# A compressed interaction network: chunks of four fields by 32 channels in place of two by 64

## The chip, the cores and the metric

The kernel runs on all 8 cores of one Trainium2 chip, each with 256 of the 2048 rows of the batch and no exchange between cores. The metric is the device time of one execution in microseconds (us), taken on the slowest core. A core has TensorE (PE, matrix products), VectorE (DVE), ScalarE (ACT), GpSimd (POOL) and SyncE (SP, which here only issues DMAs); each follows its own list of instructions in order, and semaphores tie the lists together.

## The reference, cut to what matters

```python
e = stack([tbl_f[ids[:, f]] for f in range(39)], axis=1)      # B x 39 x 16
h, outs = e, []
for i in range(3):                                            # 128 outputs a layer
    Wr = W[i].reshape(39, h.shape[1], 128)
    out = relu(einsum('bfd,bgd,fgs->bsd', e, h, Wr) + b[i][None, :, None])
    if i != 2:
        h, direct = out[:, :64], out[:, 64:]
    else:
        direct = out
    outs.append(direct)
z = sum(concatenate(outs, axis=1), axis=-1)                   # B x 256
y = relu(relu(concat([z, dense_ctx], 1) @ W_top1 + b1) @ W_top2 + b2) @ W_top3
```

All is float32. In layer 0 the second factor is `e` itself (39 fields), in layers 1 and 2 it is the 64 channels `h` of the layer before.

## The kernel before

Columns are (row, dimension) pairs: a tile has 32 rows, so 512 columns; the first and the last tile have half as many. There are 9 tiles, 0 to 8. A layer's sum over field pairs is a contraction: VectorE multiplies field data by `h` (products `z`, L590), TensorE contracts them with weights. For float32 accuracy most products are split in two: ScalarE rounds them (`z_hi`, L783), GpSimd or VectorE subtracts to get the rest (`z_lo`, L376), and TensorE takes three faster passes (L676 twice, L660 once); units of kind "full" go as one slow float32 pass (L687). `PLAN` says how many chunks each unit has and of which kind: "pool" (GpSimd makes the rest), "own" (VectorE makes it), "full".

A chunk is what one pass contracts: 128 partitions. In layers 1 and 2 it is two fields by 64 channels, 19 chunks, and one more ("lone", the 39th field) in which the two halves of the partitions hold the high and the low part of one field: 20 in all. So `x_wide` holds, for each chunk, a 512-column row of one field broadcast over partitions 0 to 63 and of another over 64 to 127, and `h` stands twice, in partitions 0 to 63 and 64 to 127 of a PSUM bank. `x_wide` has three places of 10 chunks; a tile needs two of them, so the second half of tile j can load only when the first half of layer 2 of tile j-1 is used. Layer 0 takes pairs of fields in 7 chunks of 117 partitions (`x_pairs`), multiplied with a copy of `x_base` in PSUM (`copy_x`, L774).

The embedding rows come in this way: GpSimd gathers them three tiles ahead (`gather`, L391, 128 rows of 64 bytes each, ten for a full tile), one gather behind each of its subtractions (the last of a tile's ten behind its last subtraction in layer 2); SP stores them to a DRAM array `x_rows` with columns in order (`store_fields`, L433), with the first 20 fields a second time behind the 39th ("wrap" rows, for the pairs); then SP loads base (`load_base`, L442), pairs (`load_pairs`, L448) and `x_wide` (L453, L458) from it.

The engines' order for tile j is layer 1 of j, layer 0 of j+1, layer 2 of j. When a layer is accumulated, `finish_layer` (L790) on ScalarE adds the bias, applies relu, writes `h` twice (64x512 each) and the other 64 channels to `direct01`. VectorE waits for the second copy before it goes on to the layer's products. At the start SP issues the ids, then all weights (L471 to L487, in pieces of 512 bytes), the biases, and then the stores of tile 0; VectorE adds W0 and its mirror (L541), ScalarE rounds all three layers' weights (L817), then copies the base of tile 0.

## Time and profile before

| | |
|---|---|
| time, three runs | median 435.94 us (433.95 to 436.21) |
| profiled execution | 438.32 us |
| its span, slowest core (core 1) | 436.8 us |
| spans of the eight cores | 418.8, 436.8, 424.2, 433.6, 421.7, 416.9, 409.6, 423.0 us |
| busy on core 1 | PE 334.7 (77%), DVE 281.1 (64%), ACT 181.8 (42%), POOL 259.2 (59%) |
| moved by DMA | 63.85 MB in 36088 packets, 20390 of them under 512 bytes |

A span runs from a core's first to its last instruction. Busy time counts what an engine executes, not its waits, nor the issue of DMAs. The chain of waits follows the end of the execution back, step by step, to what released it, and gives each engine or line its share of the span. The timeline lists instructions by start; a bracket gives the idle time ahead of one and what ended it. SPq is SP's queue of DMA issues: its times are how long SP needed to issue, not how long the transfer took.

### The profile page before, as it was taken

Reading aid. Unit: us, or ns where it says so; the run is one execution under the profiler, and the core shown is the slowest. Engines: PE = TensorE matmul, PEld = TensorE weight load, DVE = VectorE, ACT = ScalarE, POOL = GpSimd, SP = SyncE. Lnnn points to the kernel's source line nnn. Section 1 sums busy time; section 2 is a strip of 40 time slices with the busy share of each in tenths; the row PEclk is TensorE's granted clock in tenths of the full one; section 3 lists DMA queues with packets and bytes.
Section 4 is the critical chain, followed back from the end, with each engine's and each line's share of the span. In section 5 each row is a group of like instructions: output and inputs, shape, how many; then the busy total and the mean of one; then the engine's idle time right before and its main releaser. Section 6 shows DMA issues by size and latency. Waiting matters only on the chain.

```text
span 436.8 us, 4805 instructions; the slowest of 8 cores (409.6 to 436.8 us)
## 1 busy us (share of the span) xinstructions
PE 334.7 (77%) x1183; PEld 224.3 (51%) x1183; DVE 281.1 (64%) x301; ACT 181.8 (42%) x260; POOL 259.2 (59%) x181
## 2 busy tenths in 40 slices
PE   0004573299769935999699989949997999989997
PEld 0002463165545613565466555626665666656896
DVE  0220282376749807895879599929896899699430
ACT  0320051154426503563455358404852556374332
POOL 5871023277738914797569789917775476566330
PEclk9999557589689975999699999988999999999897
DMA  6814878997795999499969986997899489621000
GB/s 125 143 16 88 179 137 145 174 221 138 166 200 113 196 204 189 93 217 197 191 122 214 197 163 149 204 195 127 198 208 202 94 194 197 144 65 38 2 0 2
DMA packets 36088, 63.85 MB, mean 146 GB/s; under 512 B 20390, under 2 KB 29536, under 8 KB 33322
## 3 DMA queue, kind: packets, MB, share of 16 engines
q1 hardware_dynamic: 33501, 62.88, 70.3%
q0 software_dynamic: 2560, 0.66, 2.6%
q8 instruction: 11, 0.18, 0.2%
q14 instruction: 16, 0.13, 0.1%
HBM read 62.56 MB, written 0.97 MB: 145 GB/s over the span
## 4 chain that ended last, share of the span: by engine, by line
DMA 39%; PE 31%; SPq 14%; DVE 6%; issue 6%; ACT 3%; POOL 1%; DVEq 0%; ACTq 0%; POOLq 0%
DMA x_wide<-x_rows 24%; DMA x_rows<-embedding_rows 15%; PE bank L687 11%; PE bank L676 10%; PE bank L660 6%; DVE z_pool L590 3%; SPq L458 3%; SPq L487 3%; SPq L448 2%; DVE z_full L590 2%; SPq L433 2%; PE bank L710 2%; ACT z_hi_pool L783 1%; PE bank L722 1%; SPq L430 1%
## 5 line engine op out<-in xcount | busy, mean ns | idle before, releaser
L376 POOL TENSOR_TENSOR z_lo_pool<-z_pool,z_hi_pool 128x1024 fp32r<-128x1024 f32 (+2 forms) x87 | 171.4, 1980 | 87.2 <-ACT z_hi_pool L783 71.5
L783 ACT ACTIVATE z_hi_pool<-z_pool 128x1024 fp32r<-128x1024 f32 (+4 forms) x98 | 83.4, 860 | 139.0 <-DVE z_pool L590 135.6
L687 PE MATMUL bank<-z_full,w_full 128*128 128x512 f32 (+4 forms) x318 | 133.8, 557 | 0.0
L590 DVE TENSOR_TENSOR z_pool<-x_wide,bank 128x1024 f32<-128x1024 f32 (+2 forms) x90 | 84.0, 950 | 56.3 <-DMA x_wide<-x_rows 42.6
L676 PE MATMUL bank<-z_hi_pool,w_hi 128*128 128x512 f32 (+3 forms) x160 | 75.0, 473 | 40.5 <-ACT z_hi_pool L783 40.5
L391 POOL DMA_INDIRECT embedding_rows<-in_tables,table_row x80 | 76.8, 960 | 41.5 <-DVE z_lo_pool L376 25.7
L687 PEld LDWEIGHTS bank<-z_full,w_full 128*128 128x128 f32 (+2 forms) x318 | 61.5, 196 | 46.6 <-issue 41.4
L590 DVE TENSOR_TENSOR z_full<-x_wide,bank 128x1536 f32<-128x1536 f32 (+5 forms) x45 | 70.5, 1566 | 3.9 <-PE bank L687 3.9
L676 PE MATMUL bank<-z_hi_pool,w_lo 128*128 128x512 f32 (+3 forms) x160 | 62.8, 396 | 0.0
L676 PEld LDWEIGHTS bank<-z_hi_pool,w_hi 128*128 128x128 f32 (+1 forms) x160 | 32.5, 203 | 57.3 <-issue 52.6
L660 PE MATMUL bank<-z_lo_pool,w_hi 128*128 128x512 f32 (+3 forms) x160 | 58.8, 440 | 0.0
L783 ACT ACTIVATE z_hi_own<-z_own 128x1024 fp32r<-128x1024 f32 (+4 forms) x53 | 42.8, 807 | 22.8 <-DVE z_own L590 20.1
L376 DVE TENSOR_TENSOR z_lo_own<-z_own,z_hi_own 128x1024 fp32r<-128x1024 f32 (+4 forms) x44 | 44.4, 1009 | 1.3 <-ACT z_hi_own L783 1.0
L590 DVE TENSOR_TENSOR z_own<-x_wide,bank 128x1024 f32<-128x1024 f32 (+2 forms) x45 | 41.0, 911 | 5.5 <-ACT bank L790 5.5
L676 PE MATMUL bank<-z_hi_own,w_hi 128*128 128x512 f32 (+3 forms) x79 | 31.8, 406 | 12.4 <-ACT z_hi_own L783 12.3
L660 PEld LDWEIGHTS bank<-z_lo_pool,w_hi 128*128 128x128 f32 (+1 forms) x160 | 30.8, 198 | 14.3 <-issue 10.2
L676 PEld LDWEIGHTS bank<-z_hi_pool,w_lo 128*128 128x128 f32 (+1 forms) x160 | 33.1, 207 | 9.2 <-issue 4.8
L790 ACT ACTIVATE bank<-bank,b 64x512 f32<-64x512 f32 (+1 forms) x36 | 21.7, 602 | 35.2 <-PE bank L660 23.1
L740 PE MATMUL bank<-z_pool 117*128 117x256 f32 x10 | 4.6, 647 | 34.6 <-issue 34.6
L676 PE MATMUL bank<-z_hi_own,w_lo 128*128 128x512 f32 (+3 forms) x79 | 31.1, 397 | 0.0
L590 DVE TENSOR_TENSOR z_full<-x_pairs,bank 117x1536 f32<-117x1536 f32 (+2 forms) x11 | 15.4, 1407 | 22.4 <-DMA x_pairs<-x_rows 22.4
L376 POOL TENSOR_TENSOR z_hi_pool<-z_pool,z_hi_pool 64x512 fp32r<-64x512 f32 (+1 forms) x9 | 10.4, 1152 | 31.5 <-ACT z_hi_pool L783 31.5
(49 smaller groups left out, 225.0 us busy)
## 6 DMA issues: line engine op xcount, KB each, us to landing
x_wide<-x_rows SPq DMA_DIRECT2D x14, 1280.0 KB
x_wide<-x_rows SPq DMA_DIRECT2D x14, 1152.0 KB
x_pairs<-x_rows SPq DMA_DIRECT2D x21, 390.0 KB
x_pairs<-x_rows SPq DMA_DIRECT2D x21, 156.0 KB
x_wide<-x_rows SPq DMA_DIRECT2D x2, 1216.0 KB
...
```

What stands on the lines that cost most here:

```text
L376: eng.tensor_tensor(lo[r], z_of(kind, n)[r, m, cols], hi[r].bitcast(F32), ALU.subtract).then_inc(lo_made[kind], 1)
L391: pool.indirect_dma_start(out=rows[:, j % AHEAD, g * DIM:(g + 1) * DIM], out_offset=None, in_=t["tables"], in_offset=bass.IndirectOffsetOn ...
L433: sp.dma_start(dram(j, row, [[DIM, n], [GATHER_FIELDS[j] * COLS[j], gathers], [1, DIM]]), src).then_inc(x_stored[j % AHEAD], 16)
L448: sp.dma_start(chunks_of(x_pairs, j, c0, c1)[g * FIELDS:(g + 1) * FIELDS], window(j, shift(0, g), [[COLS[j], FIELDS]], c0, c1)).then_inc(d ...
L458: sp.dma_start(wide_of(j, c0, c1)[half * HALF:(half + 1) * HALF], window(j, half * PAIRED - 1, [[0, HALF]], c0, c1)).then_inc(done, 16)
L487: sp.dma_start(w_raw[layer][half * HALF:(half + 1) * HALF, c0:c1, :], bass.AP(src.tensor, (half * PAIRED + c0 - 1) * HALF * P, [[P, HALF], ...
L590: nc.vector.tensor_tensor(out, fields, by, ALU.mult).then_inc(made[kind], 1)
L660: ins = nc.tensor.matmul(acc[:, cols], w_of[r, w, :], z[r, c - c0, :], start=False, stop=(final and c == c1 - 1))
L676: nc.tensor.matmul(acc[:, cols], part[layer][r, w, :], z_hi[kind][r, n % HI_RING[kind], c - c0, cols], start=(c == 0 and part is w_hi), st ...
L687: ins = nc.tensor.matmul(acc[:, cols], w_of, z_full[r, n % FULL_RING, c - c0, cols], start=(c == 0), stop=(final and c == c1 - 1))
L783: nc.scalar.activation(z_hi[kind][r, n % HI_RING[kind], m, 0:COLS[j]], z_of(kind, n)[r, m, 0:COLS[j]], ACT.Copy).then_inc(hi_made[kind], 1)
L790: nc.scalar.activation(out, acc[part, cols], ACT.Relu, bias=bias[part, :]).then_inc(done, 1)
```

## The change

A chunk of layers 1 and 2 is now four fields by 32 channels. `x_wide` holds ten slots for a tile, each with four fields broadcast over 32 partitions each, and every slot serves two chunks: with channels 0 to 31 (part A, chunks 0 to 9) and with 32 to 63 (part B, chunks 10 to 19). The last slot has three fields, 96 partitions. `x_wide` has two places of a whole tile. The "lone" chunk is gone: each of the 20 chunks is a full one. `h` is written four times for each part, 32 partitions at a time, into a ring of three PSUM banks: a layer's finish has nine steps in place of three. Layer 1's part A is finished ahead of layer 2's roundings, the other steps of both layers go between the roundings of layer 2 (`LATE_FINISH`).

The weights lie by partition (contiguous for each one), and ScalarE issues them, the biases, and the wrap rows of tile 0. Later tiles' wrap rows are copied from DRAM to DRAM (`wrap_rows`). For tiles from 1 on, SP loads partitions 0 to 63 of `x_wide` and ScalarE partitions 64 to 127 (`load_high_wide`), for tile j+1 ahead of the second rounding of layer 1 of tile j. The loads of the top layers move to the start, into a place of their own; the top layers' first product runs output block by output block. The core of the diff:

```diff
-WIDE_RING = 3
+QUARTER = 32
+QUARTERS = P // QUARTER
+X_SLOTS = -(-FIELDS // QUARTERS)
+WIDE_CHUNKS = 2 * X_SLOTS
+WIDE_RING = 2
+H_RING = 3
...
+LATE_FINISH = ((("h2", 4),), (("h2", 5),), (("h2", 6), ("h2", 7)), (("h2", 8), ("h1", 0)),
+               (("h1", 1), ("h1", 2)), (("h1", 3), ("h1", 4), ("h1", 5)), (("h1", 6), ("h1", 7), ("h1", 8)))
...
+            def wrap_rows(j):
+
+                sp.dma_start(dram(j, FIELDS, [[1, WRAP * COLS[j]]]),
+                             dram(j, 0, [[1, WRAP * COLS[j]]])).then_inc(x_wrapped, 16)
...
+            def load_wide(j, t0, t1, done):
+
+                for q in range(QUARTERS if j == 0 else QUARTERS // 2):
+                    sp.dma_start(wide_of(j, t0, t1)[q * QUARTER:(q + 1) * QUARTER],
+                                 window(j, q * X_SLOTS, [[0, QUARTER]], t0, t1)).then_inc(done, 16)
...
             for j in range(LAST):
+                if j + 2 < TILES:
+                    store_fields(j + 2)
                 wait_z_made(sp, j, 0)
-                wait_stored(j + 1)
                 load_base(j + 1)
+                sp.wait_ge(x_wrapped, 16 * (j + 1))
                 load_pairs(j + 1)
-                if j > 1:
-                    wait_first_half_used(sp, j - 1)
-                    load_half(j, 1)
-                if j:
-                    wait_z_made(sp, j - 1, 2)
-                load_half(j + 1, 0)
                 if j == 0:
                     wait_weights(sp, (1, 2))
-                    load_half(1, 1)
+                else:
+                    wait_z_made(sp, j - 1, 2)
+                load_wide(j + 1, 0, X_SLOTS, wide_loaded[(j + 1) % WIDE_RING])
                 if j + 2 < TILES:
-                    store_fields(j + 2)
+                    wait_stored(j + 2)
+                    wrap_rows(j + 2)
...
+            def finish(j, layer, step):
+
+                acc, bias, done = (acc0, b0, out0) if layer == 0 else (acc1, b1, out1)
...
+                part, q = divmod(step, QUARTERS)
+                h = h_bank[h_place(j, ((H1_A, H1_B), (H2_A, H2_B))[layer][part])]
+                src = slice(part * QUARTER, (part + 1) * QUARTER)
+                nc.scalar.activation(h[q * QUARTER:(q + 1) * QUARTER, cols], acc[src, cols], ACT.Relu,
+                                     bias=bias[src, :]).then_inc(done, 1)
...
+            def load_high_wide(j):
+
+                if j == 1:
+                    wait_weights(act, (1, 2))
+                else:
+                    wait_z_made(act, j - 2, 2)
+                act.wait_ge(x_wrapped, 16 * j)
+                for q in range(QUARTERS // 2, QUARTERS):
+                    act.dma_start(wide_of(j, 0, X_SLOTS)[q * QUARTER:(q + 1) * QUARTER],
+                                  window(j, q * X_SLOTS, [[0, QUARTER]], 0, X_SLOTS)
+                                  ).then_inc(wide_loaded[j % WIDE_RING], 16)
...
+                    if j and i == 1 and j < LAST:
+                        load_high_wide(j + 1)
...
-                finish1(j)
+                if j == 0:
+                    load_high_wide(1)
+                for step in range(QUARTERS):
+                    finish(j, 1, step)
                 for i, u in enumerate(split_units(2)):
-                    if i == FINISH0_AT and j < LAST:
-                        finish0(j + 1)
...
                     round_z(j, 2, u)
+                    for what, step in LATE_FINISH[i]:
+                        if what == "h2":
+                            finish(j, 1, step)
+                        elif j < LAST:
+                            finish(j + 1, 0, step)
```

SP in a steady tile of the kernel before: stores of a later tile (L433), then base and pairs of the next one (L442, L448), the second half of this tile's `x_wide` and the first half of the next one's (L458, L453).

```order
L433 DMA x_rows<-embedding_rows 128x5x16 [waits rows_gathered1]
L433 DMA x_rows<-embedding_rows 128x9x16
L433 DMA x_rows<-embedding_rows 96x16
L442 DMA x_base<-x_rows 39x512 [waits full_products_made,x_stored1]
L442 DMA x_base<-x_rows 39x512 x2
L448 DMA x_pairs<-x_rows 39x1024 x3
L448 DMA x_pairs<-x_rows 39x2560 x3
L458 DMA x_wide<-x_rows 64x5120 [waits full_products_made]
L458 DMA x_wide<-x_rows 64x5120
L453 DMA x_wide<-x_rows 128x512 [waits pool_products_made]
L458 DMA x_wide<-x_rows 64x4608 x2
```

The same engine in a steady tile of the changed kernel: L395 is the store, L446 base, L452 pairs, L458 `x_wide`, L441 the copy of wrap rows.

```order
L395 DMA x_rows<-embedding_rows 128x9x16 [waits rows_gathered0]
L395 DMA x_rows<-embedding_rows 96x16
L446 DMA x_base<-x_rows 39x512 [waits full_products_made]
L446 DMA x_base<-x_rows 39x512 x2
L452 DMA x_pairs<-x_rows 39x1024 [waits x_wrapped]
L452 DMA x_pairs<-x_rows 39x1024 x2
L452 DMA x_pairs<-x_rows 39x2560 x3
L458 DMA x_wide<-x_rows 32x5120 [waits pool_products_made]
L458 DMA x_wide<-x_rows 32x5120
L441 DMA x_rows<-x_rows 16x640 [waits x_stored0]
```

The store of tile j+2 still stands ahead of base and pairs in the list, but these are now those of tile j+1, which are used before it; two loads of 32 partitions are left on SP.

ScalarE from the end of layer 1 to the middle of layer 2 in the kernel before: L790 finishes a layer, L783 rounds products.

```order
L790 ACTIVATE bank<-bank,b 64x512 [waits pool_products_used,pool_products_made]
L790 ACTIVATE bank<-bank,b 64x512
L790 ACTIVATE direct<-bank,b 64x512
L783 ACTIVATE z_hi_pool<-z_pool 128x512 [waits pool_products_made,pool_products_used]
L783 ACTIVATE z_hi_pool<-z_pool 128x1024 [waits pool_products_made,pool_products_used] x2
L783 ACTIVATE z_hi_own<-z_own 128x512 [waits own_products_made,own_products_used]
L790 ACTIVATE bank<-bank,b 64x512 [waits own_products_used,pool_products_made,tower_sums0]
L790 ACTIVATE bank<-bank,b 64x512
L790 ACTIVATE direct<-bank,b 64x512
```

The same place in the changed kernel, where L774 writes 32 partitions of `h`, L764 the direct half, and L753 rounds.

```order
L774 ACTIVATE bank<-bank,b 32x512 [waits pool_products_used]
L774 ACTIVATE bank<-bank,b 32x512 x3
L753 ACTIVATE z_hi_pool<-z_pool 128x512 [waits pool_products_made,pool_products_used]
L774 ACTIVATE bank<-bank,b 32x512
L753 ACTIVATE z_hi_pool<-z_pool 128x1024 [waits pool_products_made,pool_products_used]
L774 ACTIVATE bank<-bank,b 32x512
L753 ACTIVATE z_hi_pool<-z_pool 128x1024 [waits pool_products_made,pool_products_used]
L774 ACTIVATE bank<-bank,b 32x512 x2
L753 ACTIVATE z_hi_own<-z_own 128x512 [waits own_products_made,own_products_used]
L764 ACTIVATE direct<-bank,b 64x512 [waits tower_sums0]
L774 ACTIVATE bank<-bank,b 32x512 [waits own_products_used]
```

Four copies of layer 1 now stand ahead of the first rounding of layer 2, and the rest between its roundings.

ScalarE at the start of layer 1 in the changed kernel, with its loads of `x_wide` (L791).

```order
L753 ACTIVATE z_hi_own<-z_own 128x512 [waits own_products_made,own_products_used]
L791 DMA x_wide<-x_rows 32x5120 [waits pool_products_made,x_wrapped]
L791 DMA x_wide<-x_rows 32x5120
L753 ACTIVATE z_hi_pool<-z_pool 128x1024 [waits pool_products_made,pool_products_used] x2
L753 ACTIVATE z_hi_own<-z_own 128x1024 [waits own_products_made,own_products_used]
L781 ACTIVATE direct<-bank,b 128x512 [waits pool_products_used,tower_sums1]
```

These two issues stand between the first and the second rounding of the layer.

SP at the start of the kernel before: weights (L471 to L487) and biases (L495), then the stores of tile 0.

```order
L468 DMA ids_and_starts<-in_ids_and_starts 128x160
L471 DMA z_pool<-in_W 117x7x128 [waits pad_zero]
L475 DMA z_pool<-in_W_mirror 39x128 x2
L476 DMA z_pool<-in_W_mirror 117x6x128
L483 DMA x_wide<-in_W 128x1x128
L487 DMA x_wide<-in_W 64x19x128 x2
L483 DMA x_wide<-in_W 128x1x128
L487 DMA x_wide<-in_W 64x9x128 x2
L495 DMA b<-in_b 128x1 x3
L433 DMA x_rows<-embedding_rows 128x2x16 [waits first_rows_gathered0,first_rows_gathered1]
L433 DMA x_rows<-embedding_rows 64x16 [waits first_rows_gathered2]
```

SP at the start of the changed kernel.

```order
L475 DMA ids_and_starts<-in_ids_and_starts 128x160
L395 DMA x_rows<-embedding_rows 128x4x16 [waits first_rows_gathered0,first_rows_gathered1,first_rows_gathered2,first_rows_gathered3]
L395 DMA x_rows<-embedding_rows 112x16 [waits first_rows_gathered4]
L446 DMA x_base<-x_rows 39x256 [waits x_stored0]
L446 DMA x_base<-x_rows 39x256 x2
L452 DMA x_pairs<-x_rows 39x512 x3
L452 DMA x_pairs<-x_rows 39x1280 x3
L458 DMA x_wide<-x_rows 32x1280 x4
```

The stores of tile 0 now follow the ids at once.

## Rows read from the trace of the kernel before

**Rows 1.** The page: head, busy time (us, share, instructions) and the chain of waits.

```profile
span 436.8 us, 4805 instructions; the slowest of 8 cores (409.6 to 436.8 us)
...
PE 334.7 (77%) x1183; PEld 224.3 (51%) x1183; DVE 281.1 (64%) x301; ACT 181.8 (42%) x260; POOL 259.2 (59%) x181
...
DMA 39%; PE 31%; SPq 14%; DVE 6%; issue 6%; ACT 3%; POOL 1%; DVEq 0%; ACTq 0%; POOLq 0%
DMA x_wide<-x_rows 24%; DMA x_rows<-embedding_rows 15%; PE bank L687 11%; PE bank L676 10%; PE bank L660 6%; DVE z_pool L590 3%; SPq L458 3%; SPq L487 3%; SPq L448 2%; DVE z_full L590 2%; SPq L433 2%; PE bank L710 2%; ACT z_hi_pool L783 1%; PE bank L722 1%; SPq L430 1%
```

**Rows 2.** Stretches of core 1: us, busy PE, PEld, DVE, ACT, POOL, clock, DMA share, GB/s.

```profile
167.00:209.00 42.00, 37.62 (x121) 23.74 (x121) 33.29 (x31) 20.70 (x25) 32.57 (x21) 0.93 0.87 176
...
292.00:333.00 41.00, 37.84 (x121) 23.89 (x121) 33.99 (x32) 20.59 (x25) 27.73 (x16) 0.92 0.89 182
```

**Rows 3.** Waits of core 1: total us, times, longest.

```profile
DVE z_pool L590 <- DMA x_wide<-x_rows: 42.6, 6, 15.2
```

**Rows 4.** VectorE on core 1: start, us, line, tile, count, [idle before, releaser].

```profile
45.62 0.69 DVE L590 TENSOR_TENSOR z_full<-x_pairs,bank 117x512 f32<-117x512 f32 x1 [19.46 <-DMA x_pairs<-x_rows]
...
73.75 1.22 DVE L590 TENSOR_TENSOR z_pool<-x_pairs,bank 117x1024 f32<-117x1024 f32 x1 [6.66 <-DMA x_pairs<-x_rows]
83.95 1.23 DVE L590 TENSOR_TENSOR z_own<-x_pairs,bank 117x1024 f32<-117x1024 f32 x1 [8.98 <-DMA x_pairs<-x_rows]
...
109.31 1.82 DVE L590 TENSOR_TENSOR z_pool<-x_wide,bank 128x1024 f32<-128x1024 f32 x2 [3.49 <-DMA x_wide<-x_rows]
...
166.66 1.82 DVE L590 TENSOR_TENSOR z_pool<-x_wide,bank 128x1024 f32<-128x1024 f32 x2 [15.20 <-DMA x_wide<-x_rows]
...
209.17 1.82 DVE L590 TENSOR_TENSOR z_pool<-x_wide,bank 128x1024 f32<-128x1024 f32 x2 [6.86 <-DMA x_wide<-x_rows]
...
332.64 1.82 DVE L590 TENSOR_TENSOR z_pool<-x_wide,bank 128x1024 f32<-128x1024 f32 x2 [4.32 <-DMA x_wide<-x_rows]
...
339.43 1.21 DVE L590 TENSOR_TENSOR z_pool<-x_pairs,bank 117x1024 f32<-117x1024 f32 x1
...
347.16 1.82 DVE L590 TENSOR_TENSOR z_pool<-x_wide,bank 128x512 f32<-128x512 f32 x2 [1.99 <-ACT bank L790]
...
368.45 1.82 DVE L590 TENSOR_TENSOR z_pool<-x_wide,bank 128x1024 f32<-128x1024 f32 x2
```

**Rows 5.** TensorE on core 1 by form: count, busy us, mean ns.

```profile
L676 PE MATMUL bank<-z_hi_own,w_lo 128*128 128x512 f32 x49 | 20.2, 411 | 0.0
```

**Rows 6.** ScalarE on core 1 by form.

```profile
L790 ACT ACTIVATE bank<-bank,b 64x512 f32<-64x512 f32 x28 | 18.2, 650 | 20.0 <-PE bank L660 19.5
```

**Rows 7.** SP on core 1: DMA issues (start, us of all of them, line, count).

```profile
22.82 13.93 SPq L433 DMA_DIRECT2D x_rows<-embedding_rows  x4
...
71.69 31.30 SPq L433 DMA_DIRECT2D x_rows<-embedding_rows  x3
...
194.80 1.07 SPq L458 DMA_DIRECT2D x_wide<-x_rows  x2
209.76 5.38 SPq L433 DMA_DIRECT2D x_rows<-embedding_rows  x3
222.22 1.24 SPq L442 DMA_DIRECT2D x_base<-x_rows  x3
223.50 2.74 SPq L448 DMA_DIRECT2D x_pairs<-x_rows  x6
```

**Rows 8.** GpSimd on core 1: the fifth gather, and a tile's last.

```profile
9.64 0.94 POOL L391 DMA_INDIRECT embedding_rows<-in_tables,table_row  x1 [0.27 <-issue]
...
198.41 0.96 POOL L391 DMA_INDIRECT embedding_rows<-in_tables,table_row  x1 [0.16 <-issue]
```

**Rows 9.** VectorE on core 6: its first product of layer 0.

```profile
30.41 0.69 DVE L590 TENSOR_TENSOR z_full<-x_pairs,bank 117x512 f32<-117x512 f32 x1 [5.14 <-DMA x_pairs<-x_rows]
```

**Rows 10.** SP on core 6: the stores of tile 0.

```profile
19.81 2.18 SPq L433 DMA_DIRECT2D x_rows<-embedding_rows  x4
```

More of the change, by code:

```diff
@@ L188, in contractions, with h_place @@
     return order + [("lo", o) for o in owed]
-def lone(layer, u):
-    return layer > 0 and u == 0
-def wide_loads(c0, c1):
-    return (c0 == 0) + 2 * (c1 > 1)
-def wide_place(j, c):
-    return 2 * j - 1 + (c >= HALF_CHUNKS and j < LAST) if j else 0
-def wide_loads_up_to(n):
-    return sum(2 + i % 2 for i in range(1, n + 1) if i % WIDE_RING == n % WIDE_RING)
+def h_place(j, which):
+    return (5 * j + which) % H_RING
 def lo_on_vector(j, layer, u):
@@ L230 @@
 LATER_GATHERS = [0] + GATHERS[1:]
-STORES = [len(store_parts(j)) for j in range(TILES)]
+STORES = [len(store_parts(j)) + (0 if j else len(wrap_parts(j))) for j in range(TILES)]
 def build(nc, t):
@@ L246, in build @@
         x_pairs = sb("x_pairs", [PAIR_ROWS, PAIR_CHUNKS * TILE])
-        x_wide = sb("x_wide", [P, WIDE_RING, HALF_CHUNKS * TILE])
+        x_wide = sb("x_wide", [P, WIDE_RING, X_SLOTS * TILE])
+        top = sb("top", [P, X_SLOTS * TILE])
         z_full = sb("z_full", [P, FULL_RING, UNIT["full"], TILE])
@@ L309, in build @@
         biases_loaded = sem("biases_loaded")
+        x_wrapped = sem("x_wrapped")
         base_loaded = sem("x_base_loaded")
@@ L383, in wait_weights, with dram, window, wait_first_gathers @@
                 eng.wait_ge(w_lo_made[l], len(split_units(l)))
+        def dram(j, row, pattern):
+            return bass.AP(x_rows.tensor, X_ROWS * DIM * FIRST_ROW[j] + row * COLS[j], pattern)
+        def window(j, row, lead, c0, c1):
+            return dram(j, row + c0, [*lead, [1, (c1 - c0) * COLS[j]]])
+        def wait_first_gathers(eng, part):
+            _, g, gathers, _ = part
+            for i in range(g, g + gathers):
+                eng.wait_ge(first_gathered[i], 16)
+        def store_part(eng, j, part):
+            row, g, gathers, fields = part
+            n = fields * TILE_ROWS[j]
+            src = rows[0:n, j % AHEAD, g * DIM:(g + gathers) * DIM].rearrange("p (f d) -> p f d", d=DIM)
+            return eng.dma_start(dram(j, row, [[DIM, n], [GATHER_FIELDS[j] * COLS[j], gathers], [1, DIM]]), src)
         @block.gpsimd
@@ L670, in with_hi @@
                         r, w = operands(c)
-                        if lone(layer, u):
-                            nc.tensor.matmul(acc[:, cols], w_hi[layer][HALF:P, w, :],
-                                             z_hi[kind][HALF:P, n % HI_RING[kind], 0, cols], start=True, stop=False)
-                            continue
                         for part in (w_hi, w_lo):
@@ L890, with by_partition, wide_weights @@
     W0 = given["L0_rec_W0"]
+    def by_partition(chunks):
+        return np.ascontiguousarray(chunks.transpose(1, 0, 2)).reshape(chunks.shape[1], -1)
+    def wide_weights(W):
+        W = W.reshape(FIELDS, HALF, P)
+        f = np.minimum(np.arange(QUARTERS)[None, :] * X_SLOTS + np.arange(X_SLOTS)[:, None], FIELDS - 1)
+        halves = [W[f, part * QUARTER:(part + 1) * QUARTER].reshape(X_SLOTS, P, P) for part in range(2)]
+        return by_partition(np.concatenate(halves, axis=0))
     tables = [given[f"tbl_{i}"] for i in range(FIELDS)]
```

297 lines of the change are left out of this document (131 added, 166 removed).

## The prediction

> **What bounds the kernel now.** I read the page first. Its head gives the slowest core's span, 436.8 us [rows 1]; the profiled execution took 438.32 us, so 1.5 us lie around the span, and it is 2.4 us above the median of the runs shown, 435.94. TensorE is busy 77% and ScalarE 42%, but in the chain of waits DMA holds 39% and the loads of `x_wide` alone 24% [rows 1]: the end is set by transfers, with TensorE close behind. The table by stretches shows the same for one steady tile: the 16 DMA engines 0.87 to 0.89 busy at 176 to 182 GB/s, TensorE 37.6 to 37.8 us of some 41 to 42 [rows 2]. The waits name what is late: VectorE waited 42.6 us in six times for `x_wide` [rows 3]. VectorE's timeline shows where: each time at the first product of the second half of layer 1 (chunk 10), after 3.49, 15.20, 6.86 and at tile 6 4.32 us; tile 7 has no such wait [rows 4]. I call that product the mark of a tile. From mark to mark: 57.35 us from tile 1 to 2, 165.98 for the four tiles from 2 to 6 (41.5 each), 35.8 from 6 to 7 where nothing is late, and 104.2 from the mark of tile 6 to the end (436.8 - 332.64); the first mark stands at 109.31 [rows 4]. 109.31 + 57.35 + 165.98 + 104.16 = 436.8.
>
> **The bytes.** A full tile loads 20 chunks of 128x512 words (5.24 MB), pairs of 1.64 MB and base of 0.23 MB: 7.1 MB, in 41.5 us 171 GB/s, just what the stretches show. With four fields by 32 channels a chunk's field data serve two chunks: 10 slots, 2.62 MB, so 4.5 MB a tile. At 182 GB/s that is 24.7 us of a 40 us tile: DMA stops being a bound by volume. What is left is order and latency.
>
> **A tile without waits for `x_wide`.** I start from 35.8 us, the distance that tile 6 to 7 shows [rows 4]. Three things are added. The chunk of one field is gone, and its extra product with it: one full matmul more in layers 1 and 2, 0.41 us each at most by the matmul's mean [rows 5], whose records overlap; 0.5 in all. ScalarE must write four copies of 32 partitions before layer 2 can start, where it wrote two of 64: a copy takes 0.65 us [rows 6], and since the price of 64 partitions is the nearest row I use it for 32 (bounds 0.3 and 0.65): 1.3 us. VectorE already waits 1.99 us there, on ScalarE [rows 4], so this is on its path. The other six copies of a tile and two DMA issues (1.07 us for two on SP [rows 7]; ScalarE's own price for one isn't in the trace: 0 to 2 us, I take SP's) stand among the roundings, in a ScalarE that has room on the whole (42%), but each delays the next rounding: 0 to 2.6 us, I take 0.9. 35.8 + 0.5 + 1.3 + 0.9 = 38.5 us, with bounds 36.2 and 40.3.
>
> **What is late next.** SP's order changes too. Before, base and pairs of the next tile (222.22 and 223.50) are issued long ahead of their use, behind a store that had been issued 12 us earlier [rows 7]. Now the store of tile j+2 stands at the head of the turn, and base and pairs of j+1 behind it. That store waits for the tile's last gather, which GpSimd issues behind its last subtraction of layer 2: 198.41 + 0.96, that is 32.7 us after the mark at 166.66 [rows 4, 8]. Before, the store went out only at 209.76, 10.4 us later, since the 2.36 MB of `x_wide` issued until 195.87 (two loads of 64x4608 words) were in front of the gather, and the product that waited for them began at 209.17 [rows 4, 7]: gathers and loads share what the DMA engines can move. In the changed kernel ScalarE issues the upper half of `x_wide` (1.31 MB) at the second product of layer 1, again just ahead of that last gather. 1.31 MB at 182 GB/s are 7.2 us, so I let the gather land between 3.5 and 9 us after its issue, and take 6: 38.7 after the mark. Two store issues (1.8 each, as 5.38 for three [rows 7]) lead to 42.3; the issues of base and pairs (1.24 and 2.74 [rows 7]) run beside their own transfers, whose 1.87 MB need 10.3 us at 182 GB/s: the second part of the pairs lands near 52 (46 to 56). Layer 0's first product comes 6.8 us after the next mark (339.43 against 332.64 [rows 4]), its second part 1.1 later: 38.5 + 7.9 = 46.4. So the pairs are 5.6 us late; the idle 1.99 of VectorE ahead of layer 2, grown by the 1.3 of the two further copies, takes 3.3 of it [rows 4], and TensorE has layer 0's start to do meanwhile (some 1 us of the first two chunks). I charge 1.5 us, in bounds of 0 and 5: **a steady tile of 40 us** against 41.5.
>
> The Trainium skill's page "DMA: Bandwidth & Descriptors", section "Issuing engines are not separate DMA queues", says that transfers started by several engines run on the same 16 DMA engines and interleave, and that issuing from a second one saves only sequencer time. No row here shows an issue by ScalarE; the late gather of [rows 7, 8] agrees that queues are shared. By the rule the split itself is worth only SP's 1.07 us a tile, and the pairs lose bandwidth to ScalarE's half as I have it above; it stands behind the second rival.
>
> **The start.** VectorE's first product of layer 0 waits 19.46 us for pairs and begins at 45.62 on core 1, at 30.41 on core 6 [rows 4, 9]. SP issues all weights first, so the stores of tile 0 begin at 22.82 and 19.81, though the last of their gathers was issued by 10.6 [rows 7, 8, 10]; they then take 13.93 us on core 1 and 2.18 on core 6 [rows 7, 10], a difference whose cause the trace doesn't show. ScalarE takes the weights off SP, so the stores can go at 13 to 14: six us earlier on core 6. Against this stand the rounding of both weights ahead of the copy of the base, which must await 2.6 MB, and nine finishing steps of tile 0 in place of three (the six more below 0.65 each [rows 6]). First product: 25 to 28 where SP is quick, 34 where it is slow; I take 30. From there to the first mark core 1 needed 63.7 us, of which 6.66, 8.98 and 3.49 were waits for pairs and `x_wide` [rows 4]; without them 44.6, and 2.5 for the added copies: first mark at 77 (73 to 86).
>
> **The sum.** 77 to the first mark; five distances of 40 to tile 6's mark, 200, where 57.35 + 165.98 stood; then 104.2, with 40 for the 35.8 of tile 6 to 7 (+4.2) and 1.3 for two further copies ahead of the last tile's layer 2: 109.7. That is 386.7, and 1.5 around the span: **388 us**. Moved wrap rows (a copy within DRAM in place of one 64-byte-piece store) and the top layers' loads at the start cost nothing in it: both have a tile's time until they are used.
>
> **Rivals.** (1) *Nothing is late.* The gather lands in 3.5 us, pairs in time: tiles of 38 to 38.5. For it: DMA has fallen to 60%. Against: the order of SP above. 74 + 5 x 38.3 + 104.2 + 2.5 + 1.3 + 1.5 = 375. (2) *Pairs late by 3 us and more*, because pairs share the engines with ScalarE's half and SP is held by the store: 42 to 42.5 a tile, no gain in the steady part, all of it from the start and from tile 1 to 2. For it: 10.4 us from gather to store now. 80 + 5 x 42.2 + 104.2 + 6.4 + 1.3 + 1.5 = 404. (3) *Slower: ScalarE blocked in its DMA issue.* An issue into a full queue stops the engine: SP stood 31.30 us in three stores at 71.69 [rows 7]. SP can afford it; behind ScalarE's issue stand all roundings, so TensorE would stop as well. It costs what the queue lacks: 388 + 6 x 8 = 436, so it decides from 8 us a tile. With 10 it is 448. Against: when ScalarE issues, the last loads were issued a whole tile before and 4.5 MB are through in 25 us, so the queue should be empty. (4) *The split and the fewer bytes give nothing*, as TensorE at 37.7 of 41 were the true bound [rows 2] at a granted clock of 0.92: 434 to 438. Against: 15.20 us of idle in one place, and 35.8 where nothing is late.
>
> **How the numbers follow.** Forecast 0.5 (381 to 397), rival 1 0.2, rival 2 0.25, rival 3 0.03, rival 4 0.02. The range of 373 to 407 leaves out rivals 3 and 4 and the outer edges of the first two, about 0.15. This kernel can tell 0.5% from no change: faster 0.95, same 0.02, slower 0.03.
>
> **What would show it.** Right: no wait of VectorE for `x_wide` in steady tiles; distances of mark to mark near 40; a wait for pairs or base of 1 to 3 us in layer 0 of each tile; the first mark before 86; DMA share near 0.6; ScalarE's busy time larger by about 65 us (108 copies more). Wrong: waits behind ScalarE's DMA issue, `x_wide` still awaited, a first mark near 100, or tiles above 43 us.

## The result, and the profile after

The changed kernel took 446.28 us (median of four runs, 444.43 to 447.68) against 434.94 for the kernel before on the same chip (433.74 to 436.21): a ratio of 1.025, interval 1.019 to 1.031. It is slower by 2.5%; I had forecast 388 us. Times here are medians of all runs of a kernel; a ratio and its interval leave out the runs in which the cores of one die (0 to 3 or 4 to 7) were slowed, and are missing where too few are left. The profiled execution took 447.12 us, 1.5 of it outside the span. The page of after answers [rows 1]; its lines are the head, the busy times, and the chain of waits by engine and by line:

```profile
span 445.6 us, 4964 instructions; the slowest of 8 cores (429.6 to 445.6 us)
...
PE 345.7 (78%) x1201; PEld 225.5 (51%) x1201; DVE 283.4 (64%) x299; ACT 243.9 (55%) x368; POOL 259.6 (58%) x181
...
DMA 29%; PE 19%; ACT 17%; issue 16%; SPq 10%; DVE 7%; POOL 1%; ACTq 1%; DVEq 0%; POOLq 0%
DMA x_pairs<-x_rows 20%; DMA embedding_rows<-in_tables,table_row 9%; PE bank L654 8%; ACT bank L774 7%; PE bank L643 6%; ACT z_hi_pool L753 5%; DVE z_pool L568 4%; SPq L452 4%; ACT z_hi_own L753 3%; PE bank L631 3%; SPq L446 2%; DVE z_own L568 2%; SPq L395 2%; SPq L458 2%; PE bank L690 1%
```

The bytes did fall, from 63.85 MB to 42.88, and ScalarE's busy time rose by 62 us where I had expected 65. But the share of `x_wide` in the chain (24% in [rows 1]) has gone to `x_pairs` (20%) and to the gathers (9%); neither transfer is among the entries listed there. Core 3's waits (total us, times, longest), to be set beside [rows 3], no longer name `x_wide`:

```profile
DVE z_own L568 <- DMA x_pairs<-x_rows: 48.1, 7, 9.3
...
ACT bank L744 <- DMA x_base<-x_rows: 19.4, 6, 3.6
```

VectorE on core 3 over two marks (start, us, line, tile, count, [idle before, releaser]), as [rows 4] shows them for before:

```profile
136.40 1.81 DVE L568 TENSOR_TENSOR z_pool<-x_wide,bank 128x1024 f32<-128x1024 f32 x2
...
155.16 1.23 DVE L568 TENSOR_TENSOR z_own<-x_pairs,bank 117x1024 f32<-117x1024 f32 x1 [7.68 <-DMA x_pairs<-x_rows]
...
160.26 1.82 DVE L568 TENSOR_TENSOR z_pool<-x_wide,bank 128x512 f32<-128x512 f32 x2 [0.49 <-ACT bank L774]
...
184.99 1.81 DVE L568 TENSOR_TENSOR z_pool<-x_wide,bank 128x1024 f32<-128x1024 f32 x2
...
202.72 1.23 DVE L568 TENSOR_TENSOR z_own<-x_pairs,bank 117x1024 f32<-117x1024 f32 x1 [6.70 <-DMA x_pairs<-x_rows]
```

The mark of tile 2 stands at 136.40, that of tile 3 at 184.99. Between them VectorE waits 7.68 us for the second part of the pairs, and 6.70 one turn later. The marks of core 3 are 84.57, 136.40, 184.99, 232.49, 280.03, 326.57 and 374.57. Against [rows 4]:

| stretch | before, core 1 | forecast | after, core 3 | after less forecast |
|---|---|---|---|---|
| to the mark of tile 1 | 109.3 | 77 | 84.6 | +7.6 |
| tile 1 to 2 | 57.4 | 40 | 51.8 | +11.8 |
| tile 2 to 6 | 166.0 | 160 | 190.2 | +30.2 |
| tile 6 to the end | 104.2 | 109.7 | 119.0 | +9.3 |
| span | 436.8 | 386.7 | 445.6 | +58.9 |

A steady tile takes 47.5 us, where 41.5 were to be beaten and 40 were forecast.

**One turn of a closed chain.** I follow the tile from one awaited product of the pairs (155.16) to the next (202.72). GpSimd's last subtraction of layer 2 and the last gather (timeline of core 3):

```profile
176.62 2.38 POOL L367 TENSOR_TENSOR z_lo_pool<-z_pool,z_hi_pool 128x1024 fp32r<-128x1024 f32 x1 [1.70 <-ACT z_hi_pool L753]
179.14 0.96 POOL L403 DMA_INDIRECT embedding_rows<-in_tables,table_row  x1
```

SP's issues that follow (its columns as in [rows 7]):

```profile
185.13 1.14 SPq L395 DMA_DIRECT2D x_rows<-embedding_rows  x2
186.36 1.32 SPq L446 DMA_DIRECT2D x_base<-x_rows  x3
187.78 2.70 SPq L452 DMA_DIRECT2D x_pairs<-x_rows  x6
190.58 0.84 SPq L458 DMA_DIRECT2D x_wide<-x_rows  x2
```

The gather is issued by 180.10. The store that waits for it goes out at 185.13, base and pairs behind it from 186.36 on, and the product that waits for the pairs runs at 202.72. So 24.94 us of work from the product to the gather, 5.03 from gather to store, 1.23 to the issue of base and pairs, 16.36 until the pairs have landed: 47.56, the whole turn. Each step waits for the one ahead of it. The store is that of tile j+2, which the pairs of tile j+1 don't need; they need only SP, and SP issues in order.

ScalarE in the same turn (ACTq is its queue of DMA issues):

```profile
156.53 1.02 ACT L753 ACTIVATE z_hi_own<-z_own 117x1024 fp32r<-117x1024 f32 x1 [7.85 <-DVE z_own L568]
157.46 2.64 ACT L774 ACTIVATE bank<-bank,b 32x512 f32<-32x512 f32 x4
...
176.68 0.78 ACTq L791 DMA_DIRECT2D x_wide<-x_rows  x2
```

Two things are seen here. Its half of `x_wide` is issued at 176.68, 2.5 us ahead of the last gather; such loads took 7.1 us from issue to landing (median of core 3), so this one is in near 184, and the store that waits for the gather goes out at 185.13. And the four copies of `h` ahead of layer 2 (157.46) stand behind a rounding of layer 0 that had itself waited 7.85 us for the product of the awaited pairs.

### The profile page after: what moved, and what is told of

Read it like the earlier page. It is cut to its first block, busy times and chain, and to the rows that moved or that the text cites. A ratio compares the mean times of both kernels' runs of the same rounds, so it can differ in the third digit from the quotient of the medians.

```text
span 445.6 us, 4964 instructions; the slowest of 8 cores (429.6 to 445.6 us)
## 1 busy us (share of the span) xinstructions
PE 345.7 (78%) x1201; PEld 225.5 (51%) x1201; DVE 283.4 (64%) x299; ACT 243.9 (55%) x368; POOL 259.6 (58%) x181
## 2 busy tenths in 40 slices
DMA packets 22944, 42.88 MB, mean 96 GB/s; under 512 B 15445, under 2 KB 17710, under 8 KB 20818
## 4 chain that ended last, share of the span: by engine, by line
DMA 29%; PE 19%; ACT 17%; issue 16%; SPq 10%; DVE 7%; POOL 1%; ACTq 1%; DVEq 0%; POOLq 0%
DMA x_pairs<-x_rows 20%; DMA embedding_rows<-in_tables,table_row 9%; PE bank L654 8%; ACT bank L774 7%; PE bank L643 6%; ACT z_hi_pool L753 5%; DVE z_pool L568 4%; SPq L452 4%; ACT z_hi_own L753 3%; PE bank L631 3%; SPq L446 2%; DVE z_own L568 2%; SPq L395 2%; SPq L458 2%; PE bank L690 1%
## 5 line engine op out<-in xcount | busy, mean ns | idle before, releaser
L367 POOL TENSOR_TENSOR z_lo_pool<-z_pool,z_hi_pool 128x1024 fp32r<-128x1024 f32 (+4 forms) x96 | 181.7, 1900 | 138.2 <-ACT z_hi_pool L753 126.5
L654 PE MATMUL bank<-z_full,w_full 128*128 128x512 f32 (+6 forms) x318 | 147.0, 603 | 0.0
L753 ACT ACTIVATE z_hi_pool<-z_pool 128x1024 fp32r<-128x1024 f32 (+4 forms) x98 | 83.5, 860 | 74.5 <-DVE z_pool L568 70.3
L774 ACT ACTIVATE bank<-bank,b 32x512 f32<-32x512 f32 (+1 forms) x144 | 85.8, 596 | 26.6 <-remote 17.4
L654 PEld LDWEIGHTS bank<-z_full,w_full 128*128 128x128 f32 (+3 forms) x318 | 66.9, 213 | 54.8 <-issue 49.0
L643 PE MATMUL bank<-z_hi_own,w_hi 128*128 128x512 f32 (+3 forms) x88 | 39.0, 446 | 60.6 <-ACT z_hi_own L753 60.6
L643 PE MATMUL bank<-z_hi_pool,w_hi 128*128 128x512 f32 (+5 forms) x169 | 73.8, 441 | 10.8 <-ACT z_hi_pool L753 9.9
L753 ACT ACTIVATE z_hi_own<-z_own 128x1024 fp32r<-128x1024 f32 (+4 forms) x53 | 42.5, 802 | 50.6 <-DVE z_own L568 49.6
L643 PE MATMUL bank<-z_hi_pool,w_lo 128*128 128x512 f32 (+5 forms) x169 | 62.6, 375 | 0.0
L631 PE MATMUL bank<-z_lo_pool,w_hi 128*128 128x512 f32 (+5 forms) x169 | 60.5, 426 | 0.8 <-POOL z_lo_pool L367 0.8
L643 PEld LDWEIGHTS bank<-z_hi_pool,w_hi 128*128 128x128 f32 (+2 forms) x169 | 32.6, 193 | 26.4 <-issue 21.9
L631 PEld LDWEIGHTS bank<-z_lo_pool,w_hi 128*128 128x128 f32 (+2 forms) x169 | 31.2, 189 | 16.0 <-issue 11.8
L643 PEld LDWEIGHTS bank<-z_hi_pool,w_lo 128*128 128x128 f32 (+2 forms) x169 | 32.8, 194 | 9.6 <-issue 5.1
```

What stands on the lines that cost most here:

```text
L367: eng.tensor_tensor(lo[r], z_of(kind, n)[r, m, cols], hi[r].bitcast(F32), ALU.subtract).then_inc(lo_made[kind], 1)
L631: ins = nc.tensor.matmul(acc[:, cols], w_of[r, w, :], z[r, c - c0, :], start=False, stop=(final and c == c1 - 1))
L643: nc.tensor.matmul(acc[:, cols], part[layer][r, w, :], z_hi[kind][r, n % HI_RING[kind], c - c0, cols], start=(c == 0 and part is w_hi), st ...
L654: ins = nc.tensor.matmul(acc[:, cols], w_of, z_full[r, n % FULL_RING, c - c0, cols], start=(c == 0), stop=(final and c == c1 - 1))
L753: nc.scalar.activation(z_hi[kind][r, n % HI_RING[kind], m, 0:COLS[j]], z_of(kind, n)[r, m, 0:COLS[j]], ACT.Copy).then_inc(hi_made[kind], 1)
L774: nc.scalar.activation(h[q * QUARTER:(q + 1) * QUARTER, cols], acc[src, cols], ACT.Relu, bias=bias[src, :]).then_inc(done, 1)
```

## The experiments

In the diffs, "-" is the changed kernel (or the experiment named) and "+" the experiment.

### 1. The store behind the loads (e1_store_behind)

```diff
             for j in range(LAST):
-                if j + 2 < TILES:
-                    store_fields(j + 2)
...
                 if j + 2 < TILES:
+                    store_fields(j + 2)
                     wait_stored(j + 2)
```

> SP's store of tile j+2 stands behind the loads of tile j+1 instead of ahead of them; nothing else is changed. Theory (the loop): in the changed kernel the pairs of tile j+1 wait for the last gather of tile j+2, that gather for layer 2 of tile j-1, and layer 2 in its turn for the pairs of its own tile, so the distance of the marks, 47.5 us, is the length of this loop. With the store behind, the loop is open: VectorE's waits of 7 us for pairs and ScalarE's of 3.4 us for base go, the distance falls to 38.5 to 40.5 us, and the time to 385 to 398 us. Rival (sharing): pairs are late because they share the DMA engines with both halves of x_wide; then they stay late by 4 us and more, 44 us a tile and 420 us or more. Rival (ScalarE): nine finishing steps a layer set the distance; then 45 us and more.

403.87 us; ratio to before 0.925 (0.921 to 0.930). A steady tile of core 3, VectorE:

```profile
174.94 1.81 DVE L567 TENSOR_TENSOR z_pool<-x_wide,bank 128x1024 f32<-128x1024 f32 x2
...
189.58 1.82 DVE L567 TENSOR_TENSOR z_pool<-x_wide,bank 128x512 f32<-128x512 f32 x2 [2.12 <-ACT bank L773]
...
196.68 0.69 DVE L367 TENSOR_TENSOR z_lo_own<-z_own,z_hi_own 128x512 fp32r<-128x512 f32 x1 [1.30 <-ACT z_hi_own L752]
...
208.57 0.69 DVE L367 TENSOR_TENSOR z_lo_own<-z_own,z_hi_own 128x512 fp32r<-128x512 f32 x1 [1.73 <-ACT z_hi_own L752]
...
214.23 1.80 DVE L567 TENSOR_TENSOR z_pool<-x_wide,bank 128x1024 f32<-128x1024 f32 x2
```

39.3 us from mark to mark and no wait for a transfer: one moved call takes 8 us off each tile, and turns 2.5% slower into 7.5% faster. SP still waits for the gathers (76.7 us in six waits on core 3, 225.3 in the changed kernel), but with nothing behind the store that the next product needs. What is left are waits for ScalarE: 2.12 (1.99 in [rows 4]), 1.30, 0.33 (at 202.16) and 1.73. The three last, 3.36 us, are new: the tile of 35.8 us in [rows 4] has none of them, and 35.8 + 3.4 = 39.2. The run is still above the 385 to 398 that I had expected, since tile 1 to 2 took 48.8 us. SP in the first turn, and VectorE's wait behind it:

```profile
78.19 2.23 SPq L446 DMA_DIRECT2D x_base<-x_rows  x3
80.94 3.13 SPq L452 DMA_DIRECT2D x_pairs<-x_rows  x6
```

```profile
105.96 1.23 DVE L567 TENSOR_TENSOR z_own<-x_pairs,bank 117x1024 f32<-117x1024 f32 x1 [7.83 <-DMA x_pairs<-x_rows]
```

Base and pairs of tile 2 go out only at 78 to 81, behind the top layers' loads and the store of tile 2 that the first turn now ends with.

### 2. `x_wide` behind the pairs (e2_wide_after_pairs), 3. all four quarters on SP (e3_all_on_sp), and both (e8_loop_alone)

These leave the store at the head, so the chain closed, and change what travels beside it.

The edit of e2:

```diff
+                sp.wait_ge(pairs_loaded, 16 * PAIR_GROUPS * (j + 2))
                 load_wide(j + 1, 0, X_SLOTS, wide_loaded[(j + 1) % WIDE_RING])
```

The edit of e3; e8 has both:

```diff
-                for q in range(QUARTERS if j == 0 else QUARTERS // 2):
+                for q in range(QUARTERS):
...
-                    if j and i == 1 and j < LAST:
-                        load_high_wide(j + 1)
...
-                if j == 0:
-                    load_high_wide(1)
```

> The store stays at the head, but SP issues its half of x_wide only when the pairs of the same tile have landed. Theory (the loop, with sharing as a part of its length): the 1.31 MB of SP's half no longer share with the pairs, so their last part lands 4 to 6 us sooner than the 15 us after its issue; distance of marks 42 to 44 us, time 410 to 425 us. If transfers are served in the order of issue, SP's half costs the pairs nothing and the time stays at 446 us within 1%.

> SP issues all four quarters of x_wide behind the pairs, ScalarE none; the store stays at the head. Theory (the loop): ScalarE's half no longer stands ahead of the tile's last gather, so the 5.0 us from the gather's end to the store shrink to about 3, but 2.62 MB instead of 1.31 stand behind the pairs; where these are shared, the pairs land later: 446 us within 2%, no step to 400. Rival (ScalarE's issue is what costs): without its two issues the time falls below 430 us.

> The changed kernel with its store at the head of SP's turn, but all of x_wide issued by SP, and only when the pairs of the same tile have landed: in the closed loop nothing shares the DMA engines with the last gather or with the pairs. SP's half behind the pairs had cost 2 us a tile, ScalarE's half ahead of the gather 3.5. Theory: these add up, and what is left of 47.5 is the loop's own latency (issue and landing of gather, store, base and pairs, one after another): 41.5 to 43 us a tile, still above the 39.1 of the open loop, and 412 to 420 us. Rival (the loop as such costs nothing, only sharing does): 39 to 40 us a tile and 395 to 402 us.

436.51 us with `x_wide` behind the pairs (ratio 1.003, 0.998 to 1.008), 425.84 with all quarters on SP (median of its runs, before 436.45; no interval), 411.61 with both (0.943, 0.935 to 0.951). One turn of the first, on core 3 (GpSimd, SP, VectorE):

```profile
219.28 0.95 POOL L403 DMA_INDIRECT embedding_rows<-in_tables,table_row  x1 [0.15 <-issue]
```

```profile
225.62 1.95 SPq L395 DMA_DIRECT2D x_rows<-embedding_rows  x2
...
229.09 2.68 SPq L452 DMA_DIRECT2D x_pairs<-x_rows  x6
```

```profile
195.28 1.23 DVE L569 TENSOR_TENSOR z_own<-x_pairs,bank 117x1024 f32<-117x1024 f32 x1 [5.03 <-DMA x_pairs<-x_rows]
...
241.12 1.23 DVE L569 TENSOR_TENSOR z_own<-x_pairs,bank 117x1024 f32<-117x1024 f32 x1 [5.68 <-DMA x_pairs<-x_rows]
```

One of the second, on core 3:

```profile
212.83 0.96 POOL L403 DMA_INDIRECT embedding_rows<-in_tables,table_row  x1
```

```profile
215.80 1.02 SPq L395 DMA_DIRECT2D x_rows<-embedding_rows  x2
...
218.32 3.25 SPq L452 DMA_DIRECT2D x_pairs<-x_rows  x6
```

```profile
188.87 1.23 DVE L568 TENSOR_TENSOR z_own<-x_pairs,bank 117x1024 f32<-117x1024 f32 x1 [5.60 <-DMA x_pairs<-x_rows]
...
232.72 1.23 DVE L568 TENSOR_TENSOR z_own<-x_pairs,bank 117x1024 f32<-117x1024 f32 x1 [5.79 <-DMA x_pairs<-x_rows]
```

And of both, on core 4:

```profile
163.88 0.96 POOL L403 DMA_INDIRECT embedding_rows<-in_tables,table_row  x1 [0.16 <-issue]
```

```profile
166.27 1.02 SPq L395 DMA_DIRECT2D x_rows<-embedding_rows  x2
...
168.65 3.32 SPq L452 DMA_DIRECT2D x_pairs<-x_rows  x6
```

```profile
181.46 1.23 DVE L569 TENSOR_TENSOR z_own<-x_pairs,bank 117x1024 f32<-117x1024 f32 x1 [3.62 <-DMA x_pairs<-x_rows]
```

Gather to store is 5.39 us (225.62 - 220.23) as long as ScalarE's half is issued ahead of the gather, and 2.01 and 1.43 without. Over the five turns of each core from the pairs' product of tile 2 to that of tile 7 (40 of each kernel) the means of the four steps are, in us; the third and the fourth meet at the issue of the base, as in the forecast:

| | forecast | after | e2 | e3 | e8 |
|---|---|---|---|---|---|
| pairs' product to last gather | 24.8 | 24.95 | 25.11 | 25.01 | 25.01 |
| gather to store | 6 | 5.12 | 5.14 | 1.70 | 1.62 |
| store to base | 3.6 | 1.22 | 1.24 | 1.09 | 1.10 |
| base issued to pairs landed | 9.7 | 15.90 | 13.67 | 15.63 | 13.96 |
| turn | 44.1 | 47.2 | 45.2 | 43.4 | 41.7 |

The two edits act on one step each and add up. ScalarE's half ahead of the gather costs 3.4 us in gather to store; SP's part of `x_wide` right behind the pairs costs 1.7 to 2.2 in their landing. Without either the turn is 41.7, still above the 39.1 of experiment 1: the chain's own length sets the tile. For the second I had expected 446 within 2%, and 425.84 is what its rival said: I had not counted what the early half does to the gather. The first was worth less than expected (436.51 against 410 to 425). The last came as expected in the tile, 41.7 us, and at 411.61 just under its 412 to 420.

What is left of the landing with nothing beside it is not a lower rate. One such landing on core 4 of e8, from the issue of the base (columns as in [rows 2]):

```profile
167.40:170.00 2.60, 2.60 (x11) 1.73 (x11) 2.60 (x3) 1.30 (x2) 2.47 (x2) 1.00 0.65 71
170.00:178.00 8.00, 8.00 (x28) 4.74 (x26) 7.75 (x7) 3.78 (x6) 6.37 (x5) 1.00 0.89 208
178.00:181.40 3.40, 3.40 (x14) 2.29 (x13) 0.00 (x0) 1.04 (x1) 3.20 (x4) 1.00 0.32 54
```

For 8 us the transfers run at 208 GB/s; the 2.6 us ahead of them and the 3.4 behind, at 71 and 54, are the start and the tail of nine loads that begin behind a wait.

### 4. Gathers two by two (e4_gathers_early)

```diff
-    return range(i * GATHERS[j] // POOL_UNITS, (i + 1) * GATHERS[j] // POOL_UNITS)
+    return range(min(2 * i, GATHERS[j]), min(2 * i + 2, GATHERS[j]))
```

> GpSimd issues two gathers behind each of its first five subtractions (layer 1) of a tile's turn instead of one behind each up to the last of layer 2; the store stays at the head of SP's turn. Theory (the loop): the store then waits for nothing in layer 2, the loop is open as with the store behind: distance 38.5 to 41 us, time 385 to 402 us. Rival (it is the place of the store's own packets ahead of the pairs, not what it waits for): the distance stays above 45 us.

411.56 us, ratio 0.946 (0.939 to 0.952). No steady tile waits for pairs, so the last gather's late place was a link of the chain. SP still waits for that gather (124.5 us in six waits on core 3), but it no longer stands behind layer 2: pairs issued at 195.75 are used at 226.02. But tiles with gathers take some 43 us (39.1 without any): VectorE now waits ahead of layer 2.

```profile
192.83 1.82 DVE L568 TENSOR_TENSOR z_pool<-x_wide,bank 128x512 f32<-128x512 f32 x2 [4.97 <-ACT bank L774]
```

4.97 us in place of 2.12. GpSimd's first subtraction of layer 0 starts 16.9 us after the mark (191.64 - 174.77), in experiment 1 11.0 (185.93 - 174.94): eight of its gathers stand between, there four, and layer 2 is late by part of that. I had missed this price, some 4 us in each of four tiles.

### 5. The first turn (e5_start)

On experiment 1: the store of tile 2 ahead of the loop, the top layers' loads in the last turn.

```diff
             wrap_rows(1)
+            store_fields(2)
...
-                if j == 0:
+                if j == LAST - 1:
                     load_top()
```

> As e1 (store behind the loads), and SP stores tile 2 ahead of its first turn and loads the top layers' weights in its last turn instead of its first. In e1 base and pairs of tile 2 were issued only at 78 and 81 us, behind a store stuck for 4.3 us, 11 us of waiting for it and 8.7 us of the top layers' issues, and tile 1 to 2 took 48.8 us. Theory: without these the pairs of tile 2 are issued near 66 us, right after layer 0 of tile 1, tile 1 to 2 takes 39 to 42 us and the time is 394 to 398 us. Rival: pairs of tile 2 are late because they share the DMA engines with the two halves of x_wide; then 47 us and more stay, and 402 to 405 us.

395.64 us, ratio 0.900 (0.892 to 0.907), as expected. VectorE's first two marks on core 3:

```profile
87.07 1.81 DVE L569 TENSOR_TENSOR z_pool<-x_wide,bank 128x1024 f32<-128x1024 f32 x2
...
126.73 1.81 DVE L569 TENSOR_TENSOR z_pool<-x_wide,bank 128x1024 f32<-128x1024 f32 x2
```

39.7 us where experiment 1 had 48.8.

### 6. Who issues: e3b_open_all_on_sp and e6_weights_on_sp

On experiment 1: the first has all quarters issued by SP (the edit of experiment 3), the second the weights (W0, its mirror, W1, W2, the biases) issued by SP ahead of the stores of tile 0, in the new layout.

```diff
+            sp.dma_start(w_raw[0][0:PAIR_ROWS, :, :], t["W0"].rearrange("r (c s) -> r c s", s=P)).then_inc(w_loaded[0], 16)
...
             store_fields(0)
...
-            act.dma_start(w_raw[0][0:PAIR_ROWS, :, :], t["W0"].rearrange("r (c s) -> r c s", s=P)).then_inc(w_loaded[0], 16)
```

> As e1, with all four quarters of x_wide issued by SP, none by ScalarE. With all on SP and the store at the head, the tile was 3 to 4 us shorter than with the split, which I had not expected. Theory: ScalarE's half hurt only by standing ahead of the tile's last gather in the loop; with the loop open nobody waits for that gather, and the split is worth nothing either way: 39.1 us a tile and 404 us within 1%. Rival (the issues cost ScalarE's roundings): the tile falls to 38 us, 396 us. Rival (the split loads faster): over 408 us.

> As e1, with the weights (in the layout by partition) and biases issued by SP ahead of the stores of tile 0 instead of by ScalarE. Theory: the contiguous layout is what shortens the issue, so eight issues of 0.4 to 0.5 us stand ahead of stores that await gathers until 15 us anyway; first product of layer 0 within 2 us of e1's 25.8, time within 1% of e1. Rival: it is ScalarE's issuing that let the stores go early; then the first mark moves by 5 us and more, and the time to 409 us.

398.42 us (398.14 to 398.76, no interval) and 400.94 (ratio 0.917, 0.914 to 0.920) against 403.87 for experiment 1. With the chain open, a tile without ScalarE's half takes 39.1 us too (marks at 167.65 and 206.78 on core 3). The 1.4% of the first, where I had expected 404, lie ahead of the mark of tile 2: 129.93 on its slowest core (1), 135.79 on that of experiment 1 (3). Core 3's first mark moved from 87.02 to 81.97, but those of cores 0 to 2 stand at 83.21 to 83.75 against 80.00 to 82.57, so an earlier start isn't shown. SP at the start of the second, with the weights (core 3):

```profile
2.92 0.89 SPq L483 DMA_DIRECT2D x_wide<-in_W  x2
...
15.23 1.52 SPq L395 DMA_DIRECT2D x_rows<-embedding_rows  x2
```

The two issues of W1 and W2 take 0.89 us, and the stores begin at 15.23, 7.6 us before those of [rows 7]. So the weights in their new layout hardly hold SP up; that ScalarE issues them gains nothing that these runs show.

### 7. Fewer steps in layer 2 (e7_late_steps, e9_late_all_on_sp)

On experiment 5: four finishing steps of layer 0 move from between the roundings of layer 2 to behind the first four of the next layer 1. The second adds all quarters on SP.

```diff
-               (("h1", 1), ("h1", 2)), (("h1", 3), ("h1", 4), ("h1", 5)), (("h1", 6), ("h1", 7), ("h1", 8)))
+               (("h1", 1), ("h1", 2)), (("h1", 3),), (("h1", 4),))
...
                     round_z(j, 1, u)
+                    if j and i < 4:
+                        finish(j, 0, 5 + i)
```

> As e5, with four of the finishing steps of layer 0 moved from between the last roundings of layer 2 to behind the first four roundings of the next layer 1. In e1 VectorE waits 1.30, 0.33 and 1.74 us a tile for ScalarE's roundings that stand behind such steps, and the tile takes 39.1 us against 35.8 in the kernel before where nothing was late. Theory: these steps are the 3 us; the waits shrink by 2 us and the tile falls to 37 to 38 us, 5 to 12 us below e5. Rival (TensorE bounds the tile at 37.5 us of busy time in 39): the tile stays above 38.6 us and the time within 0.7% of e5.

> As e7, with all of x_wide issued by SP. In the open loop this had left the steady tile at 39.1 us and brought the first mark from 87 to 82 us. Theory: the same here, 38.6 us a tile and a first mark near 81: 384 to 388 us. Rival (the earlier mark belonged to the other order of the stores in that kernel): 389 to 392 us, as e7.

390.19 us, ratio 0.893 (0.889 to 0.896): the fastest version here, 1.4% under experiment 5. A steady tile falls only from 39.1 to 38.6 us, less than the 37 to 38 expected (core 3):

```profile
163.44 1.81 DVE L569 TENSOR_TENSOR z_pool<-x_wide,bank 128x1024 f32<-128x1024 f32 x2
...
185.19 0.69 DVE L367 TENSOR_TENSOR z_lo_own<-z_own,z_hi_own 128x512 fp32r<-128x512 f32 x1 [1.30 <-ACT z_hi_own L754]
...
195.70 0.69 DVE L367 TENSOR_TENSOR z_lo_own<-z_own,z_hi_own 128x512 fp32r<-128x512 f32 x1 [0.35 <-ACT z_hi_own L754]
...
200.94 1.23 DVE L367 TENSOR_TENSOR z_lo_own<-z_own,z_hi_own 128x1024 fp32r<-128x1024 f32 x1 [0.63 <-ACT z_hi_own L754]
202.08 1.81 DVE L569 TENSOR_TENSOR z_pool<-x_wide,bank 128x1024 f32<-128x1024 f32 x2
```

The wait of 1.73 us in experiment 1 has become 0.35, but 1.30 in layer 2 stays, and 0.63 in layer 1, which has the moved steps now, is new. So the late roundings were only a part of the 3 us. In this tile TensorE is busy 36.67 of the 38.64 us (36.95 of 39.29 in experiment 1): the rival, that TensorE bounds the tile, is not excluded.

The second took 392.20 us (0.899, 0.891 to 0.907), no gain, where I had expected 384 to 388 from core 3's first mark in e3b alone. The tile is 38.6 us again, but the first marks stand at 76.11 to 77.60 on cores 0 to 3 and at 78.95 to 89.38 on cores 4 to 7, and the slowest core sets the time. The first product of layer 0 runs between 23.67 and 25.62 on all eight; what differs behind it is how long SP needs to issue tile 0's pairs, on core 3 and on core 5:

```profile
20.71 2.73 SPq L452 DMA_DIRECT2D x_pairs<-x_rows  x6
```

```profile
22.32 9.47 SPq L452 DMA_DIRECT2D x_pairs<-x_rows  x6
```

In the traces of the changed kernel and of all experiments these six issues take 2.4 to 3.1 us on the cores of one die and 4.2 to 9.5 on the other's, cores 4 to 7 in e8 and e9, which ran on another chip than the other experiments, and cores 0 to 3 in the rest. Why is open.

## Why the prediction was wrong, step by step

**What bounds the kernel, and the bytes.** Right: `x_wide` was the wait, it is gone, and in the tiles of experiment 1 the DMA engines are 0.60 busy.

**A tile without waits.** 38.5 forecast, 39.1 measured with the chain open, inside the bounds of 36.2 to 40.3. The parts differ: the 1.3 us that I put ahead of layer 2 were 0.1 (2.12 against 1.99), and the 0.9 of the other copies, with the 0.5 of the extra products, were 3.4. A copy of 32x512 took 0.64 us, the upper bound that I used.

**What is late next: the step that failed is "I charge 1.5 us".** I had followed the chain from the mark to the landed pairs (52 us) and compared that with the next layer 0 at 46.4. But the pairs' product is itself where the next gather's 24.8 us begin, so the sum had to be closed over one turn. From the prediction's own numbers: from the second pairs' product (7.9 after a mark) to the end of the gather's issue (32.7 after it) 24.8, then 6, 3.6 and 9.7: 44.1 us a tile, whatever the rest does. That is 388 + 6 x 4.1 = 412.6 us, outside the range. In place of that I took covers off the lateness, 3.3 us of idle time ahead of layer 2 and 1 of TensorE. The first was hardly there: VectorE's wait ahead of layer 2 only fell from 1.99 to 0.49, because the copies stand in ScalarE's list behind the rounding that waits for the pairs, so that the wait for them moves the copies as well. And that 1.5 us went into waits for late roundings in layer 2 (1.30 at 167.38 and 0.33 at 172.85 on core 3): the work from product to gather stayed at 24.95.

**The mis-sized term** is the transfer of base and pairs: 9.7 us (52 less 42.3; 1.87 MB at 182 GB/s are 10.3, and the 1872 KB are 1.92 MB), measured 15.9. The gather's 6 (5.1) was near; SP's 3.6 was 1.2, as the base goes out right behind the issue of the store. The difference to 44.1 is -0.9 - 2.4 + 6.2 + 0.2 = 3.1, which makes the 47.2. About 2 of the 6.2 come from sharing with SP's part of `x_wide`, as the table shows (after against e2, e3 against e8). The other 4.0 to 4.3 remain with no load of `x_wide` beside the pairs. The rate of [rows 2], read while loads were queued without a gap, did carry over (208 GB/s in the turn shown above); what the term lacked were the start and the tail of nine loads behind a wait.

**The Trainium skill's rule** ("DMA: Bandwidth & Descriptors", section "Issuing engines are not separate DMA queues"), that transfers started by several engines run on the same 16 DMA engines, held: with the chain open, the issue by ScalarE and that by SP both give 39.1 us. With it closed, the early half cost 3.4 us, as the table shows: the gather, started by a third engine, lands behind what ScalarE had asked for.

**The start.** The first product came at 24.02 (forecast 30), but the mark 60.6 us behind it (47): 84.6, inside 73 to 86 by two misses that nearly cancel. Of the 13.6 I have taken apart only this much: core 3 is one of the cores on which SP's issue of tile 0's pairs was slow, 7.85 us; on cores 4 to 7, where it took 2.44 to 2.75, the first mark stood at 76.86 to 80.42. **The first distance** of 51.8 is the same chain: SP issues base and pairs of tile 2 at 87.00 to 88.72, behind the store of tile 3's rows. **The end:** of the +9.3, 8.0 are once more the chain's (tile 6 to 7 took 48.0), 1.3 the last tile.

**The rivals.** (2), pairs late with the store in front, named the mechanism, but at 42 to 42.5 us it had the price of a wait and not of a loop. (3), ScalarE blocked in its issue, was the only slower case that I priced, and wasn't it: two issues took 0.78 us. So the chance of 0.03 for slower stood on the wrong case; the loop deserved it. Of the signs that I named, "tiles above 43 us" spoke.
